# A decoder layer on one Trainium2 core: the expert stage computed for routed tokens only, on 128-slot pages, in place of all experts for all tokens

## The chip, the cores and the metric

One core of a Trainium2 chip runs the whole layer as one program. The metric is the time of one execution in device microseconds (us), the median of a few runs. The engines are PE (matrix products), DVE (vector), ACT (scalar functions), POOL (GpSimd) and SP (which only issues transfers). Each works through its own instruction queue in order; semaphores order the queues against each other. 128 x 512 means 128 partitions by 512 elements.

## The reference, cut to what matters

32 sequences of 128 tokens, width 128: 4096 tokens.

```python
x = layernorm(x + attn(x))            # causal linear attention, 16 heads of 8
x = layernorm(x + scan(x, ctx))       # an elementwise recurrence over the 128 positions
logits = x @ router_w.T + expert_bias             # 160 experts
top_w, top_idx = top_k(sigmoid(logits), 8)
top_w = 2.5 * top_w / (sum(top_w) + 1e-9)
combine[token, top_idx] = top_w                   # zero elsewhere
h1w = silu(einsum('th,eih->eti', x, w_gate)) * combine.T[:, :, None]   # 64 wide per expert
routed = einsum('eti,ehi->th', h1w, w_down)
x = layernorm(x + routed + silu(x @ w_gate_shared.T) @ w_down_shared.T)
```

## The kernel before, in words

The tokens go through in 8 tiles of 512 (4 sequences, `BT = 4`). For a tile, `front` computes attention, the recurrence, the router and the combine weights, and `experts_tile` computes the experts. **All 160 experts are applied to all tokens**: two experts at a time fill the 128 rows of PE, which gives 80 pairs, and with the shared expert 81 steps (`STEPS`). One step is, in this order: three products for the hidden layer (`first_products`, L851 to L853; the weights and the tokens are each split into a high and a low part, hence three), Silu on ACT (L477), the combine weights spread over the rows by a product with a selection matrix (`combine_rows`, L1016), a multiplication on DVE (L757), a rounded copy on ACT (L483), the difference on POOL (L389), and, five steps later (`LAG`), three products down (`second_products`, L851 to L853 again). The expert weights are streamed through a ring of four slots by SP, from a copy `split_experts` in memory that holds the two parts and is made while the first tile is computed (L498, L786, L337).

The order in every queue is written out by hand. Within one step, each engine first does its part of the experts of tile t, then step s of `front` for tile t+1: the constants `PROJECT_AT` to `COMBT_AT` say at which of the 81 steps each piece of `front` stands. So the attention and the routing of the next tile are spread thinly between the expert steps. Only for the first tile does `front` run by itself, ahead of all experts: that is the stretch from the start to about 105 us. The inverse square roots of the three norms are begun on DVE (`seed`) and iterated on POOL (`newton`). The last norm, of tile t-1, is spread the same way (`last_norm`). The tiles 1 to 6 run in a hardware loop of two tiles.

Of the kernel before, what the change touches and what calls it, by code (L numbers as in the profile page):

```python
# [6 lines left out]
ALU = mybir.AluOpType  # L21
ACT = mybir.ActivationFunctionType
F32 = mybir.dt.float32
F32R = mybir.dt.float32r
BF16 = mybir.dt.bfloat16
I32 = mybir.dt.int32

P = 128
SEQ = 128
# [5 lines left out]
NE, INTER = 160, 64  # L35
PAIRS = NE // 2
STEPS = PAIRS + 1
LAG = 5
CH = 4
NCH = PAIRS // CH  # L40
SLOTS = 4
ROUNDS = NCH // SLOTS
GE = 32
NG = NE // GE
EPS = 1e-5
MAGIC = 0x5F3759DF
HSLOTS = 6

PROJECT_AT = (2, 3, 5, 6)
ENERGY_AT = (20, 23, 27, 30)  # L50
HEADS_AT = (26, 33)

GATE_AT, ROPE_AT, QKT_AT = 9, 9, 14
GATED_AT = 35
RMS_AT, PRE1_AT, X1_AT = 39, 42, 47
X1T_AT, MIX_AT, XOT_AT = 49, 51, 57
PRE2_AT, X2_AT, X2T_AT = 58, 63, 65
XL_AT, LOGITS_AT, TOP_AT, COMBT_AT = 67, 69, 72, 80

TURN_AT, PRE3_AT, STATS3_AT, OUT_AT = 6, 8, 13, 19  # L60
# [3 lines left out]
HIGH_AT = (21, 22, 23, 24)  # L64
SPLIT_LEAD = 7

CHAIN = 26
OUT_CHAIN = 4


class Tile:


    def __init__(self, it, base):
        self.it, self.base = it, base

    def at(self, k, more=0):
        if self.it is None:
            return self.base * k + more
        return self.it * (2 * k) + (self.base * k + more)  # L80

    def after(self, n):
        return Tile(self.it, self.base + n)

    @property
    def par(self):
        return self.base % 2


def wait(eng, sem, value):  # L90

    if not isinstance(value, int) or value > 0:
        eng.wait_ge(sem, value)

# [5 lines left out]
        ("rw", NE), ("rbias", NE), ("wgs", INTER))  # L100


def build_program(nc, xT, xtok, cT, first, later, wg12, wds, sel, experts, out):
    tokens = xT.shape[1]
    TILES = tokens // N
    LOOPS = (TILES - 2) // 2
    assert TILES == 2 * LOOPS + 2

    with ExitStack() as ctx:
        def sb(name, shape, dt=F32):  # L110
            return ctx.enter_context(nc.sbuf_tensor(name, shape, dt))

        def sem(name):
            return ctx.enter_context(nc.semaphore(name))

        scratch = nc.dram_tensor("split_experts", [P, PAIRS, 4, P], F32, kind="Internal").ap()
# [11 lines left out]
        hmask_s, tm1_s, rw_f, rbias_s, wgs_f = (  # L128
            views["hmask"], views["tm1"], views["rw"], views["rbias"], views["wgs"])
        ln_w, ln_b, w_col, u_col = (views["cols"][:, k:k + 1] for k in range(4))  # L130
        wg12_s = sb("wg12_s", [HD, 2, P])
        wg_s = sb("wg_s", [P, P])
        wow_s = sb("wow_s", [P, P])
        wc_s = sb("wc_s", [P, 2, P])
        lnb_wide, attn_bias = sb("lnb_wide", [P, P]), sb("attn_bias", [P, P])
        exp_s = sb("exp_s", [P, 3])
        identb = sb("identb", [P, P], BF16)
        sel_s = sb("sel_s", [3 * GE, 16, P], BF16)
        decay_a, decay_b = sb("decay_a", [P, BT, SEQ]), sb("decay_b", [P, BT, SEQ])
        rwh, rwl = sb("rwh", [P, NE], F32R), sb("rwl", [P, NE], F32R)  # L140
        wgsh, wgsl = sb("wgsh", [P, INTER], F32R), sb("wgsl", [P, INTER], F32R)
        wds_f, wdsh, wdsl = sb("wds_f", [INTER, P]), sb("wdsh", [INTER, P], F32R), sb("wdsl", [INTER, P], F32R)
        ring = sb("ring", [P, SLOTS, CH, 4, P], F32R)

        raw = sb("raw", [P, 2, CH, 2, P])


        xT_s, xtok_s, cT_s = sb("xT_s", [P, N]), sb("xtok_s", [P, BT, P]), sb("cT_s", [P, BT, SEQ])
        qk = sb("qk", [P, BT, 2 * P])
        qkr = sb("qkr", [P, BT, 2 * P])  # L150
        v_tok = sb("v_tok", [P, BT, P])

        v_head = sb("v_head", [P, BT, NR * (P + HD)])
        kT, q_head = sb("kT", [P, N]), sb("q_head", [P, NR, N])
        q_late = sb("q_late", [P, BT, HALF])
        state = sb("state", [P, BT, P])
# [4 lines left out]
        x_bias = sb("x_bias", [P, BT, P])  # L161
        sums = sb("sums", [P, BT])
        pre1, x1 = sb("pre1", [P, BT, P]), sb("x1", [P, BT, P])
        ek, en = sb("ek", [P, BT, SEQ]), sb("en", [P, BT, SEQ])
        ekv, scan_a, scan_b = sb("ekv", [P, BT, SEQ]), sb("scan_a", [P, BT, SEQ]), sb("scan_b", [P, BT, SEQ])
        mix1, mix2, xo = sb("mix1", [P, BT, SEQ]), sb("mix2", [P, BT, SEQ]), sb("xo", [P, BT, SEQ])
        pre2 = sb("pre2", [P, BT, P])
        x2 = sb("x2", [P, 2, BT, P])
        xh, xl = sb("xh", [P, 2, N], F32R), sb("xl", [P, 2, N], F32R)
        logits, probs = sb("logits", [P, BT, NE]), sb("probs", [P, BT, NE])  # L170
        rest = sb("rest", [P, BT, NE])
        top8 = sb("top8", [P, BT, 8])
        norm8 = sb("norm8", [P, BT])
        parts = sb("parts", [P, BT, NG, 3, GE], BF16)
        combT = sb("combT", [3 * GE, 2, NG, N], BF16)
        carrier = sb("carrier", [P, 4])
        stats, mv = sb("stats", [P, BT, 6]), sb("mv", [P, BT, 2])
        nt = sb("nt", [P, 4, BT])


        act_s = sb("act_s", [P, 2, N])
        hw = sb("hw", [P, 3, N])
        hh, hl = sb("hh", [P, HSLOTS, N], F32R), sb("hl", [P, HSLOTS, N], F32R)
        y_out = sb("y_out", [P, BT, P])
        yT = gated
        ostats, omv, ont = sb("ostats", [P, BT, 6]), sb("omv", [P, BT, 2]), sb("ont", [P, 4, BT])

        ps_h = ctx.enter_context(nc.psum_tensor("ps_h", [P, 2, N], F32))
        ps_c = ctx.enter_context(nc.psum_tensor("ps_c", [P, 2, N], F32))
        ps_y = ctx.enter_context(nc.psum_tensor("ps_y", [P, N], F32))  # L190
        ps_f = ctx.enter_context(nc.psum_tensor("ps_f", [P, 3, N], F32))


        first_in, const_in, raw_in = sem("first_in"), sem("const_in"), [sem("raw_in0"), sem("raw_in1")]
        prep_mm, prep_step, exp_cols = sem("prep_mm"), sem("prep_step"), sem("exp_cols")
        prep_done, zeroed, split_hi, low_begun, split_done = (
            sem("prep_done"), sem("zeroed"), sem("split_hi"), sem("low_begun"), sem("split_done"))
        stored = [sem(f"stored{i}") for i in range(SLOTS)]

        x_in, x_bias_ready = sem("x_in"), sem("x_bias_ready")  # L200
        qkv_ready, silu_qk, v_copied = sem("qkv_ready"), sem("silu_qk"), sem("v_copied")
        gate_ready, gate_copied = sem("gate_ready"), sem("gate_copied")
        roped, kT_ready, kT_copied = sem("roped"), sem("kT_ready"), sem("kT_copied")
        qT_ready, q_act, q_dve = sem("qT_ready"), sem("q_act"), sem("q_dve")
        state_ready, state_masked = sem("state_ready"), sem("state_masked")
        energy_ready, energy_masked = sem("energy_ready"), sem("energy_masked")
        heads_done, gated_ready = sem("heads_done"), sem("gated_ready")
        proj_ready, squares, pre1_ready = sem("proj_ready"), sem("squares"), sem("pre1_ready")
        x1_ready, x1T_ready, exps = sem("x1_ready"), sem("x1T_ready"), sem("exps")
        xo_ready, xoT_ready, pre2_ready = sem("xo_ready"), sem("xoT_ready"), sem("pre2_ready")  # L210
# [902 lines left out]
```

## Time and profile before

| | |
|---|---|
| three runs | 1518.45, 1523.32, 1525.21 us; median 1523.32 |
| span of the profiled execution | 1521.0 us, first to last instruction; no time of its own beside the span is given |
| PE busy | 1318.2 us, 87% |
| POOL busy | 973.2 us, 64% |
| DVE, ACT busy | 924.4 us (61%), 843.7 us (55%) |
| chain that ended last | POOL 42%, issue 30%, PE 16%, DVE 8% |
| mean granted clock of PE | 0.941 of full speed |
| transfers | 190 MB, 125 GB/s over the span |

The busy share says how long an engine had work in hand; the chain says what the end of the program waited for, going back step by step. An engine that is busy for 64% and leads the chain is one on which others wait, over and over, for short times. "Issue" is time in which an engine waited for nothing that the profile shows. The granted clock is a share of 2.4 GHz; 0.50 is 1.2 GHz.

### The profile page before, as it was taken

What the parts mean: (1) busy time and instruction counts of PE and PEld (TensorE: products, weight loads), DVE (VectorE), ACT (ScalarE), POOL (GpSimd) and SP (SyncE); (2) the same over time, 40 slices, a digit from 0 to 9 for tenths busy, and PEclk for the clock granted to TensorE, in tenths of its full rate; (3) what the DMA queues carried; (4) which work ended last, traced back from release to release, by engine and by line L of the source; (5) the groups of instructions that cost most, each with busy time, mean ns of one, the idle gap of its engine ahead of it and who ended that gap; (6) DMA issues with size and microseconds to landing.
All of it is one profiled execution on the core that took longest, in us unless ns stands there. A gap on an engine that the chain in (4) does not pass through costs nothing.

```text
span 1521.0 us, 25857 instructions
## 1 busy us (share of the span) xinstructions
PE 1318.2 (87%) x7814; PEld 913.0 (60%) x7814; DVE 924.4 (61%) x1706; ACT 843.7 (55%) x1537; POOL 973.2 (64%) x1070
## 2 busy tenths in 40 slices
PE   5449976999889997989978998889988999789997
PEld 3236654666656675656656666566656667566675
DVE  3356557774576747656577655757466674774543
ACT  2035555664656655565555655556455655557664
POOL 2126677675666756656667666657567676667876
PEclk7568999999999998999999999999999999999999
DMA  5202553533334333433424343333333333344441
GB/s 174 90 21 84 167 166 127 197 114 119 115 119 148 125 125 108 143 113 119 139 88 155 111 146 111 112 134 115 129 125 132 122 136 115 107 139 139 157 158 59
DMA packets 31175, 190.29 MB, mean 125 GB/s; under 512 B 3464, under 2 KB 3536, under 8 KB 10448
## 3 DMA queue, kind: packets, MB, share of 16 engines
q1 hardware_dynamic: 31024, 188.51, 36.6%
q8 instruction: 67, 1.10, 0.3%
q14 instruction: 84, 0.69, 0.1%
HBM read 165.43 MB, written 23.07 MB: 124 GB/s over the span
## 4 chain that ended last, share of the span: by engine, by line
POOL 42%; issue 30%; PE 16%; DVE 8%; POOLq 1%; ACT 1%; DMA 1%; SPq 0%; DVEq 0%; ACTq 0%
POOL hl L389 36%; PE ps_h L851 2%; PE ps_h L853 2%; PE ps_h L852 2%; PE ps_y L851 2%; PE ps_c L1016 2%; PE ps_y L852 2%; PE ps_y L853 2%; DVE hw L757 1%; POOL nt L352 1%; POOL nt L350 1%; POOL nt L354 1%; PE ps_f L847 1%; POOL nt L356 1%; PE ps_f L922 1%
## 5 line engine op out<-in xcount | busy, mean ns | idle before, releaser
L389 POOL TENSOR_TENSOR hl<-hw,hh 128x512 fp32r<-128x512 f32 (+1 forms) x648 | 855.7, 1327 | 424.7 <-ACT hh L483 419.1
L757 DVE TENSOR_TENSOR hw<-act_s,ps_c 128x512 f32<-128x512 f32 x640 | 433.9, 684 | 477.3 <-PE ps_c L1016 390.1
L477 ACT ACTIVATE act_s<-ps_h 128x512 f32<-128x512 f32 (+1 forms) x648 | 384.8, 595 | 340.9 <-PE ps_h L853 332.2
L483 ACT ACTIVATE hh<-hw 128x512 fp32r<-128x512 f32 (+1 forms) x648 | 405.5, 626 | 221.2 <-DVE hw L757 216.5
L851 PE MATMUL ps_h<-xh,ring 128*128 128x512 f32 x640 | 377.3, 590 | 6.0 <-ACT act_s L477 3.3
L1016 PE MATMUL ps_c<-combT,sel_s 96*128 96x512 bf16 x640 | 254.9, 398 | 40.7 <-DVE hw L757 40.0
L851 PE MATMUL ps_y<-hh,ring 128*128 128x512 f32 x640 | 259.3, 405 | 1.6 <-POOL hl L389 1.5
L852 PE MATMUL ps_h<-xl,ring 128*128 128x512 f32 x640 | 259.4, 405 | 0.0
L852 PE MATMUL ps_y<-hl,ring 128*128 128x512 f32 x640 | 258.9, 404 | 0.0
L853 PE MATMUL ps_h<-xh,ring 128*128 128x512 f32 x640 | 258.4, 404 | 0.0
L853 PE MATMUL ps_y<-hh,ring 128*128 128x512 f32 x640 | 255.6, 399 | 0.0
L1016 PEld LDWEIGHTS ps_c<-combT,sel_s 96*128 96x128 bf16 x640 | 62.9, 98 | 227.7 <-issue 149.5
L851 PEld LDWEIGHTS ps_h<-xh,ring 128*128 128x128 f32 x640 | 130.6, 204 | 29.6 <-issue 14.0
L851 PEld LDWEIGHTS ps_y<-hh,ring 128*128 128x128 f32 x640 | 124.0, 194 | 33.8 <-POOL hl L389 2.9
L853 PEld LDWEIGHTS ps_h<-xh,ring 128*128 128x128 f32 x640 | 124.1, 194 | 31.0
L853 PEld LDWEIGHTS ps_y<-hh,ring 128*128 128x128 f32 x640 | 123.5, 193 | 30.9
L852 PEld LDWEIGHTS ps_y<-hl,ring 128*128 128x128 f32 x640 | 123.8, 193 | 29.0
L852 PEld LDWEIGHTS ps_h<-xl,ring 128*128 128x128 f32 x640 | 126.6, 198 | 18.8 <-issue 1.7
L847 PE MATMUL ps_f<-first_s,x 128*128 128x128 f32 x64 | 13.3, 342 | 71.8 <-DVE x L569 71.8
L569 DVE TENSOR_SCALAR x<-pre,mv,nt 128x128 f32<-128x128 f32 x64 | 59.8, 994 | 14.9 <-POOL nt L356 14.9
L847 PEld LDWEIGHTS ps_f<-first_s,x 128*128 128x128 f32 x64 | 8.5, 169 | 77.1 <-DVE x L569 77.1
L624 DVE TENSOR_TENSOR energy<-ps_f,later_s 128x512 f32<-128x512 f32 x64 | 43.4, 684 | 13.8 <-PE ps_f L922 7.5
(162 smaller groups left out, 1101.0 us busy)
## 6 DMA issues: line engine op xcount, KB each, us to landing
ring<-split_experts SPq DMA_DIRECT2D x140, 1024.0 KB, 4.9
split_experts<-ring SPq DMA_DIRECT2D x20, 1024.0 KB, 6.4
raw<-in_experts SPq DMA_DIRECT2D x20, 512.0 KB, 4.5
xT_s<-in_xT SPq DMA_DIRECT2D x8, 256.0 KB, 4.8
xtok_s<-in_xtok SPq DMA_DIRECT2D x8, 256.0 KB, 4.9
cT_s<-in_cT SPq DMA_DIRECT2D x8, 256.0 KB, 5.1
out<-y_out SPq DMA_DIRECT2D x8, 256.0 KB, 5.3
q_head<-in_sel SPq DMA_DIRECT2D x1, 768.0 KB, 11.3
```

What stands on the lines that cost most here:

```text
L350: last = pool.tensor_tensor(z, y, y, ALU.mult)
L389: pool.tensor_tensor(hl[0:rows, slot], hw[0:rows, (s - 1) % 3], hh[0:rows, slot].bitcast(F32), ALU.subtract).then_inc(hl_ready, 1)
L477: act.activation(act_s[0:rows, bank], ps_h[0:rows, bank], ACT.Silu).then_inc(act_ready, 1)
L483: act.activation(hh[0:rows, ring_at(t, s - 1, HSLOTS)], hw[0:rows, (s - 1) % 3], ACT.Copy).then_inc(hh_ready, 1)
L569: last = dve.tensor_scalar(dst[:, b], src[:, b], m[:, b, 0:1], tmp[:, 1, b:b + 1], ALU.subtract, ALU.mult)
L624: dve.tensor_tensor(energy[:, u % 2, k], ps_f[:, k].rearrange("p (h n) -> p h n", n=HALF), cmask_s[:].unsqueeze(1).to_broadcast([P, 8, HALF]),
L757: dve.tensor_tensor(hw[:, slot], act_s[:, bank], ps_c[:, bank], ALU.mult).then_inc(hw_ready, 1)
L847: return pe.transpose(dst, src, ident_ap)
L851: pe.matmul(dst, wh, mh, start=start, stop=False, skip_group_check=True)
L852: pe.matmul(dst, wh, ml, start=False, stop=False, skip_group_check=True)
L853: return pe.matmul(dst, wl, mh, start=False, stop=stop, skip_group_check=True)
L1016: pe.matmul(ps_c[:, (s + t.par) % 2], sel_s[:, q], combT[:, t.par, g], start=True, stop=True).then_inc(c_ready, 1)
```

## The change

The expert stage is taken out of the tile loop, and the program becomes three parts that follow each other.

**Part 1, `attention` and `routing`.** 9 rounds of 46 steps: in round r every queue interleaves, step by step, the attention of tile r with the routing of tile r-1. The roots are wholly on DVE (`rsqrt`, 13 small operations one after another), the copies of v and all of q_head on ACT. `routing` ends with a place for each of a token's 8 choices: pages of 128 slots belong to one expert, a running count by PE (`RANK_AT`, products with a triangle and with ones) and DVE (`STATE_AT`, `KEY_AT`) gives page and slot. POOL then writes each token's row to its 8 places in `x_pages` in memory, 32 indirect transfers of 128 rows a tile. `x_pages` is zeroed at the start: 26 transfers of 1 MB, issued by SP ahead of the second tile's loads. The shared expert and x2 go to `base`, which stays on chip.

**Part 2, the pages.** 416 pages, a fixed count (256 for the 32768 choices and one more for each of 160 experts), in 52 groups of 8. For each group: one load of its rows (512 KB), 8 loads of one expert's weights each (64 KB, address read from the table `owner_row` by `value_load`), 8 transposes, 8 products up, 16 down, Silu, copies, one store of 512 KB to `y_pages`. Half of the weight loads are issued in ACT's queue, the others in SP's. The matrices are single fp32 products, not split in three.

**Part 3, the collection.** 256 indirect transfers on POOL fetch each token's 8 rows; DVE adds them, weighted, to `base` and does the last norm.

The steps of a round, and the loop over rounds that PE, ACT and DVE share:

```diff
+PROJECT_AT = (1, 2, 3, 4)
+GATE_AT, ROPE_AT, QKT_AT = 7, 6, 12
+ENERGY_AT = (18, 21, 24, 27)
+HEADS_AT = (23, 30)
+GATED_AT = 32
+RMS_AT, PRE1_AT, X1_AT = 36, 38, 42
+ROUND = 46
+X1T_AT, MIX_AT, XOT_AT = 0, 2, 9
+PRE2_AT, X2_AT, X2T_AT = 10, 13, 14
+LOGITS_AT, TOP_AT, SHARED_AT = 16, 19, 18
+BASE_AT, RANK_AT, STATE_AT = 22, 23, 25
+KEY_AT, SCATTER_AT, WEIGHT_AT = 28, 31, 32
...
+            for r in range(TILES + 1):
+                for s in range(ROUND):
+                    if r >= 1:
+                        routing(r - 1, s)
+                    if r < TILES:
+                        attention(r, s)
```

SP's queue: zeroing, the loads of the tiles, then the pages (`span` is 16, `WS` and `XS` are 3):

```diff
+            for k in range(PAGES * P // (P * span)):
+                rows = x_pages[k * P * span:(k + 1) * P * span, :].rearrange("(p r) n -> p (r n)", p=P)
+                sp.dma_start(rows, got[:].rearrange("p a b n -> p (a b n)")[:, 0:span * P]).then_inc(pages_zero, 16)
+            for t in range(1, TILES):
+                sp.wait_ge(gate_ready, t)
+                sp.wait_ge(x_bias_ready, t)
+                if t >= 2:
+                    sp.wait_ge(xo_ready, t - 1)
+                load_tile(t)
...
+            for g in range(GROUPS):
+                if g >= XS:
+                    sp.wait_ge(turned, 2 * (g - XS + 1))
+                sp.dma_start(x_s[:, g % XS], paged(x_pages, g)).then_inc(page_in[g % XS], 16)
+                if g >= WS:
+                    sp.wait_ge(down_done, g - WS + 1)
+                for q in range(GP // 2):
+                    e = sp.value_load(owner_row[0:1, g * GP + q:g * GP + q + 1], min_val=0, max_val=NE - 1)
+                    sp.dma_start(w_s[:, g % WS, q], experts[bass.ds(e, 1)].rearrange("a p n -> (a p) n")
+                                 ).then_inc(w_in[g % WS], 16)
```

POOL's queue, part 1 and part 3:

```diff
+            def scatter(t):
+                pool.wait_ge(index_ready, t + 1)
...
+                for b in range(BT):
+                    for j in range(TOP):
+                        where = index[:, t * BT + b, j:j + 1]
+                        pool.indirect_dma_start(x_pages, bass.IndirectOffsetOnAxis(where, 0),
+                                                x2[:, t % 2, b], None).then_inc(scattered[t % 2], 16)
...
+            for c in range(CHUNKS):
+                if c >= GS:
+                    pool.wait_ge(summed, c - GS + 1)
+                for j in range(TOP):
+                    where = index[:, c, j:j + 1]
+                    pool.indirect_dma_start(got[:, c % GS, j], None, y_pages,
+                                            bass.IndirectOffsetOnAxis(where, 0)).then_inc(gathered[c % GS], 16)
```

ACT in part 2:

```diff
+            def pages_up(g):
+                for k in range(2):
+                    act.wait_ge(up_done, 2 * g + k + 1)
+                    for h in range(2):
+                        last = act.activation(ph[h * INTER:(h + 1) * INTER, g % 2, 4 * k:4 * k + 4],
+                                              page_h[k][0:INTER].rearrange("p (q n) -> p q n", q=4), ACT.Silu)
+                    last.then_inc(up_act, 1)
+            def pages_down(g):
+                act.wait_ge(down_done, g + 1)
...
+                act.activation(py[:, g % YS, :, INTER:P], page_y[g % 2][1].rearrange("p (q n) -> p q n", q=GP),
+                               ACT.Copy).then_inc(y_high, 1)
+                act.wait_ge(y_high, g + 1)
+                act.wait_ge(y_low, g + 1)
+                act.dma_start(paged(y_pages, g), py[:, g % YS]).then_inc(y_stored[g % YS], 16)
+            def later_weights(g):
+                for q in range(GP // 2, GP):
+                    e = act.value_load(owner_row[0:1, g * GP + q:g * GP + q + 1], min_val=0, max_val=NE - 1)
+                    act.dma_start(w_s[:, g % WS, q], experts[bass.ds(e, 1)].rearrange("a p n -> (a p) n")
+                                  ).then_inc(w_in[g % WS], 16)
...
+            for g in range(GROUPS + 1):
+                if g < GROUPS:
+                    pages_up(g)
+                if g >= 1:
+                    pages_down(g - 1)
+                    if g - 1 + WS < GROUPS:
+                        later_weights(g - 1 + WS)
```

PE in part 2 (8 transposes; 8 products; 16 products), and DVE in part 3:

```diff
+            for g in range(GROUPS + 2):
+                if g < GROUPS:
+                    pages_turn(g)
+                if 1 <= g <= GROUPS:
+                    pages_up(g - 1)
+                if g >= 2:
+                    pages_down(g - 2)
...
+            def collect(c):
+                own = base[:, c]
+                dve.wait_ge(gathered[c % GS], 16 * TOP * uses(c, GS))
+                for j in range(TOP):
+                    ins = dve.scalar_tensor_tensor(out=own, in0=got[:, c % GS, j], scalar=weights[:, c, j:j + 1], in1=own,
+                                                   op0=ALU.mult, op1=ALU.add)
```

Removed with it: `experts_tile` and its steps on all engines, `split_experts` and the splitting of the weights, the ring, the combine weights as a matrix (`parts`, `combT`, `sel`), the hardware loop.

## Rows read from the trace of the kernel before

**Rows 1.** The page: span, busy time of each engine with its share.

```profile
span 1521.0 us, 25857 instructions
PE 1318.2 (87%) x7814; PEld 913.0 (60%) x7814; DVE 924.4 (61%) x1706; ACT 843.7 (55%) x1537; POOL 973.2 (64%) x1070
```

**Rows 2.** The chain that ended last, share of the span by engine.

```profile
POOL 42%; issue 30%; PE 16%; DVE 8%; POOLq 1%; ACT 1%; DMA 1%; SPq 0%; DVEq 0%; ACTq 0%
```

**Rows 3.** Stretches: PE, PEld, DVE, ACT, POOL busy (count), PE clock, DMA share, GB/s.

```profile
28.00:52.30 24.30, 18.38 (x328) 11.98 (x328) 5.16 (x8) 2.11 (x2) 7.80 (x4) 0.50 0.71 261
52.30:69.80 17.50, 3.83 (x9) 2.57 (x9) 6.98 (x31) 2.54 (x9) 5.14 (x24) 0.60 0.00 0
69.80:87.40 17.60, 3.30 (x12) 2.10 (x12) 10.99 (x32) 1.15 (x3) 2.38 (x12) 0.50 0.13 45
87.40:101.30 13.90, 2.85 (x12) 2.63 (x13) 9.20 (x27) 1.26 (x2) 0.00 (x0) 0.50 0.00 0
200.00:1480.00 1280.00, 1154.90 (x6632) 801.58 (x6631) 810.28 (x1463) 747.19 (x1361) 866.74 (x942) 0.97 0.38 130
```

**Rows 4.** PE in order of time, first tile alone: start, us, line, instructions.

```profile
8.29 5.34 PE L864 MATMUL ps_f<-first_s,xT_s 128*128 128x384 f32 x8 [1.49 <-DMA cT_s<-in_cT]
21.93 1.94 PE L847 MATMUL ps_f<-first_s,qkr 128*128 128x128 f32 x8 [7.43 <-DVE qkr L608]
23.80 2.07 PE L883 MATMUL ps_f<-v_tok,qkr 64*128 64x128 f32 x8
28.02 1.98 PE L901 MATMUL ps_f<-q_head,kT 32*64 32x256 f32 x16 [2.15 <-DVE q_head L617]
```

**Rows 5.** DVE in order of time, first tile alone.

```profile
17.68 1.23 DVE L594 TENSOR_TENSOR qkr<-qk,later_s 128x1024 f32<-128x1024 f32 x1
57.52 0.17 DVE L550 TENSOR_SCALAR nt<-sums 128x4 f32<-128x4 f32 x1 [4.53 <-ACT mix L448]
57.72 0.17 DVE L551 TENSOR_SCALAR nt<-nt 128x4 int32<-128x4 int32 x1
61.97 1.12 DVE L642 SCALAR_TENSOR_TENSOR pre<-ps_f,nt,x_bias 128x128 f32<-128x128 f32 x4 [2.10 <-POOL nt L356]
64.57 0.17 DVE L550 TENSOR_SCALAR nt<-mv 128x4 f32<-128x4 f32 x1
68.58 1.11 DVE L569 TENSOR_SCALAR x<-pre,mv,nt 128x128 f32<-128x128 f32 x4 [3.36 <-POOL nt L356]
93.35 1.00 DVE L713 MAX8 top<-probs 128x8 f32<-128x160 f32 x4
```

**Rows 6.** One line on DVE, L569: shortest, median, longest ns, all tiles, then 60 to 90 us.

```profile
L569 DVE TENSOR_SCALAR x<-pre,mv,nt x64: 333/1294/1302, 68.6 to 1339.5; 128x128 f32<-128x128 f32 x64
L569 DVE TENSOR_SCALAR x<-pre,mv,nt x8: 339/342/346, 68.6 to 85.8; 128x128 f32<-128x128 f32 x8
```

**Rows 7.** PE in order of time at full clock, between expert steps.

```profile
329.92 1.06 PE L847 MATMUL ps_f<-first_s,qkr 128*128 128x128 f32 x8 [1.21 <-DVE qkr L608]
330.92 1.16 PE L883 MATMUL ps_f<-v_tok,qkr 64*128 64x128 f32 x8
```

**Rows 8.** Groups by line, shapes apart: busy us, mean ns.

```profile
L389 POOL TENSOR_TENSOR hl<-hw,hh 128x512 fp32r<-128x512 f32 x640 | 845.6, 1328 | 389.5 <-ACT hh L483 383.9 <-POOL nt L352 2.4 <-POOL ont L352 0.9
L488 ACT ACTIVATE gated<-ps_y 128x512 f32<-128x512 f32 x8 | 4.7, 589 | 2.4 <-PE ps_y L853 2.4
L477 ACT ACTIVATE act_s<-ps_h 64x512 f32<-64x512 f32 x8 | 4.7, 585 | 2.3 <-PE ps_h L853 2.3
```

**Rows 9.** SP's queue in order of time: issue of transfers, fixed address, then from registers.

```profile
2.48 0.43 SPq L249 DMA_DIRECT2D cT_s<-in_cT  x1
454.28 0.34 SPq L247 DMA_DIRECT2D xT_s<-in_xT  x1
454.82 0.34 SPq L248 DMA_DIRECT2D xtok_s<-in_xtok  x1
```

**Rows 10.** Page part 6: transfer, count, KB each, median us from issue to landing.

```profile
xT_s<-in_xT SPq DMA_DIRECT2D x8, 256.0 KB, 4.8
```

More of the change, by code:

```diff
@@ L319, in _ @@
+            for t in range(TILES):
+                sp.wait_ge(out_ready, t + 1)
+                sp.dma_start(out[:, t * BT:(t + 1) * BT, :], base[:, t * BT:(t + 1) * BT]).then_inc(out_stored, 16)
             sp.wait_ge(out_stored, 16 * TILES)
@@ L392, in experts_tile @@
-            def experts_tile(t, first=False, last=False):
-                for s in range(STEPS + 1):
-                    c, odd = divmod(s + SPLIT_LEAD - 3, CH)
-                    if first and not odd and SLOTS <= c < NCH:
-                        low_half(c)
-                    if s > 0:
-                        experts_step(t, s)
-                    if not first:
-                        last_root(t.after(-1), s)
-                    if not last:
-                        if s == 10:
-                            front(t.after(1))
-                        roots(t.after(1), s)
@@ L500, in experts_tile @@
-            def experts_tile(t, first=False, last=False):
-                for s in range(STEPS + 1):
-                    experts_step(t, s)
-                    if first and (s + SPLIT_LEAD - 1) % CH == 0 and SLOTS <= (s + SPLIT_LEAD - 1) // CH < NCH:
-                        high_half((s + SPLIT_LEAD - 1) // CH)
-                    if s == LAG - 1 and not first:
-                        copy_y(t.after(-1))
-                    if not last:
-                        front(t.after(1), s)
+                    act.wait_ge(x2T_ready, t + 1)
@@ L552, in seed @@
                 dve.tensor_scalar(a, a, -0.5, None, ALU.mult)
[L553 to L565 removed]
+                chain(dve.tensor_scalar(y.bitcast(I32), z.bitcast(I32), -1, MAGIC, ALU.mult, ALU.add), sem_)
@@ new lines, in rsqrt, with moments @@
+                for _ in range(3):
+                    chain(dve.tensor_tensor(z, y, y, ALU.mult), sem_)
+                    chain(dve.tensor_tensor(z, z, a, ALU.mult), sem_)
+                    chain(dve.scalar_tensor_tensor(out=y, in0=z, scalar=1.5, in1=y, op0=ALU.add, op1=ALU.mult), sem_)
+            def moments(src, st, m, sem_):
+                dve.tensor_copy(carrier[:, 0:1], src[:, 0, 0:1])
+                for b in range(BT):
+                    last = dve.bn_stats(st[:, b], src[:, b])
+                chain(last, sem_)
+                dve.tensor_copy(carrier[:, 0:1], st[:, 0, 0:1])
+                for b in range(BT):
+                    last = dve.bn_aggr(m[:, b], st[:, b])
+                chain(last, sem_)
@@ L820, in _ @@
+                if s == WEIGHT_AT + 1:
+                    for i in range(4):
+                        last = dve.tensor_scalar(owner_dump[0:TABLE_P, i], ends[0:TABLE_P, t % 2], pageid_s[0:TABLE_P, i:i + 1],
+                                                 0.0, ALU.is_le, ALU.add, accum_out=counts[0:TABLE_P, i, t:t + 1])
+                    after(last, step2)
+            def pk(ins):
+                chain(ins, prep_step)
             dve.wait_ge(first_in, 32)
@@ L829, in _ @@
             dve.wait_ge(prep_done, 1)
+            dve.wait_ge(const_in, 32)
+            pk(dve.tensor_copy(tri_b[:], tri_f))
             dve.wait_ge(zeroed, 4)
[L831 to L839 removed]
@@ L840, in _ @@
-            for s in range(STEPS):
-                last_norm(t, s)
+            for r in range(TILES + 1):
+                for s in range(ROUND):
+                    if r >= 1:
+                        routing(r - 1, s)
+                    if r < TILES:
+                        attention(r, s)
+            live = slice(0, TABLE_P)
+            settle(step2)
+            chain(dve.tensor_scalar(counts2[live], counts[live], NE - 0.5, -float(NE), ALU.is_ge, ALU.mult), step2)
+            chain(dve.tensor_tensor(counts[live], counts[live], counts2[live], ALU.add), step2)
```

1120 lines of the change are left out of this document (471 added, 649 removed).

## The prediction

> **What bounds the kernel now.** I read the page first: PE is busy for 87% of 1521.0 us [rows 1]. The chain comes next, and it names POOL (42%) and "issue" ahead of PE [rows 2]: the expert steps hand each other work PE, ACT, DVE, ACT, POOL, PE, and POOL's difference of 1.33 us is the longest hand in it [rows 8]. The windows show that this is one regime: from 200 to 1480 us PE is busy for 1155 of 1280 us at clock 0.97 [rows 3]. So nearly the whole time is 640 expert steps, and what runs beside them is hidden in them. The change takes all of them out. What it puts there has no cover left, so the sum is made anew, part by part, and not as a difference. The only stretch that shows attention and routing without cover is the first tile, up to 101 us, at clock 0.50 to 0.60 [rows 3]; part 1 is priced from it.
>
> **Part 1: nine rounds.** Attention alone takes 61.4 us before, from the first projection at 8.29 to the end of x1 at 69.7 [rows 4, 5]. Of this, 3.3 us was a wait for constants ahead of the rope at 17.68. The roots go from POOL to DVE: the first took 57.52 to 61.97, the second 64.57 to 68.58; now each is 13 small operations at 0.20 spacing, 2.6 us, which saves 3.2. That leaves 55 us. It starts at about 13 us, when the constants have landed: round 0 ends at **68**.
>
> A full round has the routing of the tile before in the same queues. I walk it in order of the steps, from x1 ready = 0, PE at 1.2 GHz, because in rows 3 PE was at half clock with these products even when busy for 18 of 24 us. ACT's exponentials and four projections with three copies each: 7.5. DVE, with seven operations of the recurrence woven into the rope: 13.3. Transposes of q and k and the state, 4.0 us [rows 4]: 17.4; meanwhile DVE does the routing's second norm, to 20. x2 transposed, logits, first energies (2.0, [rows 4]): 26.6. Now the routing stands ahead of the attention in DVE's queue: top 8, replace and index, 12 operations like those of which four take 1.0 [rows 5], hold back the second energy masking to 31. Second energies 33.2, RANK's 23 small products 36.5, heads and third energies 43.8, fourth 47.3. KEY and the index (some 18 operations on DVE of 0.2 to 0.5, 5 in all, estimated from the same rows) hold the last masking to 52; heads 57.5. That is energies and heads, 24.3 alone (the window from 28 us, [rows 3]), in 33. Gate, output products and squares: 62.8, as 52.3 to 57.5 before. Two roots (5.2), pre and norm (1.1 each), moments (1.4): 72. With hand-overs I take **74**. The bounds: 55, if all routing fell into attention's waits, and 96, if none did, with the routing alone at about 41 (17.6 + 13.9 us in rows 3, less 5 for the three bf16 parts, plus RANK, STATE, KEY and index at 15). Seven such rounds: **518**. The last round is routing alone to the index: **40**.
>
> One wait is new. The 26 zero transfers (27.3 MB) stand in SP's queue ahead of tile 1's loads. The steady stretch moved 130 GB/s at a DMA share of 0.38 [rows 3], so 342 at full share: 80 us, from 6 us on. Tile 1 lands at about 88 and was wanted at 69. Behind that wait stand all of PE's queue and with it round 1: **20**. Without the share's scaling (261 GB/s at 0.71 as measured) it is up to 40; with the loads slipping between, 0.
>
> Part 1 is 68 + 20 + 518 + 40 = **646**.
>
> **The scatter.** 32 indirect transfers a tile on POOL. No row shows one. Below, SP issues a plain transfer of 128 rows in 0.43 [rows 9]; above, a transfer from issue to landing takes 4.8 [rows 10], if each waited for the last. Between them POOL's own pass over 128 x 512 takes 1.33 [rows 8]. POOL has to read 128 places and write 128 pairs of addresses in a program, so I take a price near its pass, i = **1.1**. The scatters of a tile, 35 us, hide under the next round (until i = 2.3); those of the last tile are bare: 35 and 6 for landing and the first page, **41**. The Trainium skill (DMA: Bandwidth & Descriptors, Specifications) gives 1 us to the first byte for transfers from GpSimd against 0.6 from SP or ACT; i = 1.0 would make my sum 29 us less; no run here shows it.
>
> **Part 2: 52 groups.** ACT per group: four Silu of 64 x 512 at 0.585, a copy at 0.589 [rows 8], the store's issue 0.43 [rows 9], hand-overs 0.2: 3.5. Then four weight loads stand in its queue ahead of the next group's Silu. An issue from registers is 0.34 with 0.20 before the next [rows 9], 0.54 together. The value load itself is in no row: nothing at the low end, and at the high end a landing (4.8, [rows 10]). It reads one number and tests two bounds; four or five register steps at the 0.20 of rows 9 give 0.9. I take w = **1.4**. ACT: 3.5 + 5.6 = **9.1** a group. SP carries 0.43 + 5.6 = 6.0. If the two queues shut each other out while they issue, ten issues at 0.43 are 4.3, still covered. PE: 8 transposes, 8 products up and 16 down, each fp32 product two instructions (in rows 4 the four state products count x8): 56 instructions. Eight cost 1.0 to 1.1 us at full clock [rows 7] and 1.9 to 2.0 at half [rows 4]: 7.3 or 13.5. At half clock PE would be busy without a gap, and the window with such load ran at 0.97 [rows 3]; I take 7.3, covered. Transfers: 1.5 MB at 342 GB/s, 4.6, covered. DVE three copies, 2.1. So 52 x 9.1 = **473**, with 18 to fill and drain **491**. Bounds: with w = 0.54 ACT takes 5.7, PE's 7.3 decides, 398; with w = 3, 824; PE at half clock throughout, 720.
>
> **Part 3.** 256 gathers at 1.1 are 282. DVE's sums, 8 a chunk of at most 0.35 (the longest of such operations, rows 5: 1.12 for four, begun 0.26 apart), 2.8 against POOL's 8.8, are covered. Start 3, and at the end landing, eight sums, norm and store, 14: **299**. With i = 0.43 DVE decides: 160.
>
> Sum: 646 + 41 + 491 + 299 = 1477 in span. The span before, 1521.0, lies 2.3 below the median of the runs, so **1480** in device time against 1523.32. That is 43 us of gain on four prices I had to estimate. It is gone at i = 1.25, or w = 1.61, or rounds of 80 us.
>
> **Rivals.**
>
> *Indirect transfers are dear.* POOL is the bound of part 3 with nothing beside it, so each 0.1 costs 29 us (256 + 32 of them). At i = 1.7 the time is 1653. For it: nothing in the trace comes near POOL writing addresses row by row, and DVE and POOL do hold each other up: L569 takes 340 ns alone and 1294 beside POOL [rows 6]. If each gather is also held by one DVE sum of 0.3, 77 us more. The Trainium skill (SBUF — State Buffer, A bandwidth-pool intuition) says just this of transfers from GpSimd: 620 ns alone, 3100 beside a DVE copy, because the address writer is locked out. Against: in part 3 DVE works for 2.8 of 8.8 us. By those two figures alone the sum would be 1342 or at least 2056; the trace agrees on the lock, and shows nothing of the transfer.
>
> *Value loads are dear.* At w = 2.0, 52 x 2.4 = 125 more: 1605, slower. For it: they sit in ACT's queue, in order, with nothing behind which to hide; against: only register work is involved.
>
> *Rounds are longer.* 85 us a round gives 1557, slower; the walk shows four places where one queue holds back the other chain, and misses may add up. Against: its pieces all have rows.
>
> *All is cheaper.* i = 0.7 and w = 1.0 give 1480 - 115 - 83 = 1282; either alone, 1365 or 1397. For it: SP's 0.43 and 0.54 are the only measured issues.
>
> **How the numbers follow.** My forecast (1400 to 1560 with nothing far off) has 0.42; of it 0.25 lies below 1516, 0.07 within 0.5% of 1523.3, which is about what a measurement can tell, and 0.10 above. Cheaper: 0.26. Dear gathers 0.16, dear value loads 0.10, long rounds 0.06. Faster 0.51, same 0.07, slower 0.42. The likeliest is 1480 with a range of its own of 1400 to 1560; to leave out no more than 2 in 10 the range takes in most of the cheaper case and most of both dear ones: 1340 to 1660.
>
> **What would show it.** Right: rounds of 74 us with PE at 1.2 GHz; a hole of some 20 us after the first; POOL's issues 1.1 apart; pages at 9.1 a group with ACT without gaps between its queue's issues and Silu; part 3 with POOL the chain. Wrong: POOL's spacing over 1.25, weight loads over 1.6 apart, PE at 1.2 GHz through part 2 (13.5 a group, 230 us more), or a part 3 where DVE's sums take longer than eight gathers.

## Result and the profile after

The changed kernel takes 1409.59 us (median, 1406.91 to 1415.16) against 1520.88 us for the kernel before on the same chip: ratio 0.928, interval 0.926 to 0.929. That is 111 us faster; the forecast was 1480, a gain of 43, in a range of 1340 to 1660. Which of the nine rounds, the pages or the collection gave the other 68?

The page of the kernel after, its span and busy times (beside [rows 1]), then the chain (beside [rows 2]):

```profile
span 1408.4 us, 18862 instructions
PE 668.2 (47%) x6238; PEld 514.0 (36%) x6238; DVE 597.0 (42%) x2032; ACT 259.4 (18%) x537; POOL 519.7 (37%) x529
...
PE 21%; POOL 19%; DVE 17%; ACTq 12%; issue 11%; ACT 9%; SPq 5%; DMA 4%; POOLq 0%; DVEq 0%
```

PE's busy time is halved, and no engine is busy for half the span. The chain has no leader any more: each part has its own. So the parts are read one by one, in the stretches of the windows (columns as in [rows 3]): round 0 without its first 12 us, round 1, a later round, the last round up to its index, the last scatter, a piece of the pages, the collection.

```profile
12.00:63.50 51.50, 30.30 (x362) 19.47 (x361) 18.29 (x64) 9.31 (x28) 0.00 (x0) 0.62 1.01 425
63.50:143.70 80.20, 41.94 (x415) 27.70 (x415) 45.41 (x173) 13.09 (x34) 16.53 (x17) 0.59 0.22 83
417.20:485.50 68.30, 42.18 (x415) 27.45 (x415) 44.99 (x173) 12.80 (x34) 34.60 (x34) 0.57 0.14 43
553.80:590.40 36.60, 12.71 (x53) 7.69 (x53) 24.88 (x95) 3.71 (x6) 17.36 (x17) 0.55 0.10 30
590.40:635.40 45.00, 0.18 (x1) 0.21 (x2) 3.25 (x19) 0.00 (x0) 30.65 (x32) 0.50 0.25 78
720.00:800.00 80.00, 60.36 (x543) 53.73 (x542) 19.35 (x30) 26.58 (x45) 0.00 (x0) 0.81 0.61 190
1075.40:1408.40 333.00, 0.00 (x0) 0.00 (x0) 127.20 (x472) 0.00 (x0) 242.91 (x256) 0.50 0.22 57
```

Set against the terms of the forecast, in us (measured: the bounds of these windows; the stall is round 1 less a later round, 80.2 - 68.3):

| term | forecast | measured | difference |
|---|---|---|---|
| round 0 ends | 68 | 63.5 | -4.5 |
| stall behind the zeros | 20 | 11.9 | -8.1 |
| seven rounds | 7 x 74 = 518 | 478.4, 68.3 each | -39.6 |
| last round to its index | 40 | 36.6 | -3.4 |
| last scatter, first page | 41 | 45.0 | +4.0 |
| pages | 491 | 440.0 | -51.0 |
| collection | 299 | 333.0 | +34.0 |
| sum | 1477 | 1408.4 | -68.6 |

The rounds and the pages were priced too high, the indirect transfers too low. Where the prices are read:

POOL's scatters and gathers (shortest, median, longest ns, as in [rows 6]), then POOL in order of time in the bare scatter, where DVE has nothing to do, and in the collection:

```profile
L263 POOL DMA_INDIRECT x_pages<-x,index x256: 954/958/1884, 123.9 to 629.5; - x128
L279 POOL DMA_INDIRECT got<-y_pages,index x256: 940/944/1075, 1075.4 to 1395.1; - x128
```

```profile
623.23 0.96 POOL L263 DMA_INDIRECT x_pages<-x,index  x1 [0.30 <-issue]
624.50 0.96 POOL L263 DMA_INDIRECT x_pages<-x,index  x1 [0.30 <-issue]
...
1200.74 0.94 POOL L279 DMA_INDIRECT got<-y_pages,index  x1 [0.30 <-issue]
1201.99 0.94 POOL L279 DMA_INDIRECT got<-y_pages,index  x1 [0.30 <-issue]
```

An indirect transfer costs POOL 0.95 us and 0.30 until the next: 1.25 to 1.26. Some scatters in the rounds take longer, up to 1.88 us. One of them, and what DVE did meanwhile:

```profile
489.14 1.88 POOL L263 DMA_INDIRECT x_pages<-x,index  x1 [0.30 <-issue]
489.05 1.20 DVE L493 TENSOR_TENSOR_SCAN scan_a<-decay_a,ekv 128x512 f32<-128x512 f32 x1
```

ACT in order of time over one page group (8.90 us from store to store, a long one), and SP's queue beside it:

```profile
803.83 0.34 ACTq L363 DMA_DIRECT2D y_pages<-py  x1
804.87 4.76 ACTq L368 DMA_DIRECT2D w_s<-in_experts  x4
809.67 1.19 ACT L351 ACTIVATE q_head<-pa 64x512 f32<-64x512 f32 x2 [5.87 <-issue]
810.89 1.19 ACT L351 ACTIVATE q_head<-pb 64x512 f32<-64x512 f32 x2
812.10 0.60 ACT L359 ACTIVATE py<-pr 128x512 f32<-128x512 f32 x1
812.73 0.34 ACTq L363 DMA_DIRECT2D y_pages<-py  x1
```

```profile
808.60 3.60 SPq L232 DMA_DIRECT2D w_s<-in_experts  x4
812.24 0.43 SPq L227 DMA_DIRECT2D x_s<-x_pages  x1
```

ACT never rests between its queue's issues and its Silu, as forecast; the 0.70 us ahead of the first weight load belong to its value load. The page stores of all groups give the pace (the line's shortest, median, longest ns, then first and last start):

```profile
L363 ACTq DMA_DIRECT2D y_pages<-py x52: 326/338/374, 651.7 to 1072.5; - x52
```

51 groups in 420.8 us are 8.25 each. With the forecast's 3.5 us of other ACT work, a weight load is (8.25 - 3.5) / 4 = 1.19 us.

### The profile page after: what moved, and what is told of

The parts are those of the page before. It is cut to its first block, busy times and chain, and to the rows that moved or that the text cites. A ratio compares the mean times of both kernels' runs of the same rounds, so it can differ in the third digit from the quotient of the medians.

```text
span 1408.4 us, 18862 instructions
## 1 busy us (share of the span) xinstructions
PE 668.2 (47%) x6238; PEld 514.0 (36%) x6238; DVE 597.0 (42%) x2032; ACT 259.4 (18%) x537; POOL 519.7 (37%) x529
## 4 chain that ended last, share of the span: by engine, by line
PE 21%; POOL 19%; DVE 17%; ACTq 12%; issue 11%; ACT 9%; SPq 5%; DMA 4%; POOLq 0%; DVEq 0%
POOL got L279 17%; ACTq L367 7%; ACT q_head L351 5%; ACTq L368 5%; PE pa L762 4%; SPq L209 3%; PE pa L742 2%; POOL x_pages L263 2%; DVE energy L455 2%; PE pa L775 2%; DMA x_s<-x_pages 2%; ACT py L359 2%; DMA cT_s<-in_cT 2%; PE pb L801 1%; PE pa L857 1%
## 5 line engine op out<-in xcount | busy, mean ns | idle before, releaser
L279 POOL DMA_INDIRECT got<-y_pages,index x256 | 242.9, 949 | 522.6 <-DMA y_pages<-py 444.9
L263 POOL DMA_INDIRECT x_pages<-x,index x256 | 261.7, 1022 | 282.5 <-DVE index L602 206.9
L685 DVE SCALAR_TENSOR_TENSOR base<-got,weights,base 128x128 f32<-128x128 f32 x256 | 90.6, 354 | 202.1 <-DMA got<-y_pages,index 194.1
L847 PE MATMUL pa<-first_s,x_s 128*128 128x128 f32 x416 | 78.3, 350 | 121.3 <-DMA x_s<-x_pages 121.3
L665 DVE COPY energy<-pa 128x512 f32<-128x512 f32 x104 | 69.2, 687 | 126.5 <-PE pa L847 126.4
L847 PEld LDWEIGHTS pa<-first_s,x_s 128*128 128x128 f32 x416 | 61.8, 180 | 127.5 <-DMA x_s<-x_pages 72.3
L857 PE MATMUL pa<-energy,w_s 128*64 128x128 f32 x416 | 79.5, 353 | 41.9 <-DMA w_s<-in_experts 41.8
L857 PEld LDWEIGHTS pa<-energy,w_s 128*64 128x64 f32 x416 | 63.2, 181 | 56.7 <-DMA w_s<-in_experts 52.6
L857 PE MATMUL pb<-energy,w_s 128*64 128x128 f32 x416 | 71.6, 330 | 0.2
L762 PE MATMUL pa<-energy,v_head 64*32 64x64 f32 x2048 | 65.5, 311 | 0.7
L857 PEld LDWEIGHTS pb<-energy,w_s 128*64 128x64 f32 x416 | 63.6, 175 | 2.5 <-issue 1.9
```

Of the source, the lines that this page charges most:

```text
L263: pool.indirect_dma_start(x_pages, bass.IndirectOffsetOnAxis(where, 0), x2[:, t % 2, b], None).then_inc(scattered[t % 2], 16)
L279: pool.indirect_dma_start(got[:, c % GS, j], None, y_pages, bass.IndirectOffsetOnAxis(where, 0)).then_inc(gathered[c % GS], 16)
L685: ins = dve.scalar_tensor_tensor(out=own, in0=got[:, c % GS, j], scalar=weights[:, c, j:j + 1], in1=own, op0=ALU.mult, op1=ALU.add)
L762: last = pe.matmul(pa[32 * j:32 * j + 32, 2, n0:n0 + HALF], v_head[toks, b, r * P + 32 * j:r * P + 32 * j + 32], energy[toks, j // 2, j % ...
L847: last = pe.transpose(page_T[k][:, q * P:(q + 1) * P], x_s[:, g % XS, 4 * k + q], ident_s)
L857: last = pe.matmul(page_h[k][0:INTER, q * P:(q + 1) * P], w_s[:, g % WS, 4 * k + q, 0:INTER], pT[:, g % 2, 4 * k + q], start=True, stop=True)
```

## The experiments

In all of them the theory is that the sum's terms are real and separate: ACT's queue paces the pages, POOL's issues pace the collection, and the order of DVE's queue paces the rounds.

**All weight loads in SP's queue.**

```diff
-                for q in range(GP // 2):        # SP
+                for q in range(GP):
-                for q in range(GP // 2, GP):    # ACT
+                for q in range(GP, GP):
```

> All 8 weight loads of a group go into SP's queue, none into ACT's. Theory (the pages are paced by ACT's own queue: 3.4 us of its work and 4 loads at about 1.25 us, 8.4 a group): ACT falls to 3.4 us and SP, with 8 loads at 1.07 to 1.25 us and 0.43 for the rows, becomes the pace at 9.5 to 10.9 us a group, so part 2 takes 55 to 130 us more: 1465 to 1540 us. Rival (the loads' landing, or one shared issuer of transfers, sets the pace): the same issues in one queue, no change, 1400 to 1420 us. Rival (PE at a part of its clock sets the pace): no change either as long as SP stays under 8.4 us.

Measured: 1520.48 us, ratio to the kernel before 0.9997 (0.9978 to 1.0016). SP's queue, then the page stores (form as above):

```profile
803.72 9.43 SPq L232 DMA_DIRECT2D w_s<-in_experts  x8
```

```profile
L363 ACTq DMA_DIRECT2D y_pages<-py x52: 326/326/355, 667.4 to 1186.4; - x52
```

519.0 us for 51 groups are 10.2 each: 0.43 for the rows and eight loads at 1.2. The theory held. With all issues in one queue the program takes as long as the kernel before, so the 111 us of gain hang on the split; that the two times are so nearly equal is chance.

**The same loads from fixed addresses.** The weights of fixed experts are used in place of the routed ones.

```diff
-                    e = sp.value_load(owner_row[0:1, g * GP + q:g * GP + q + 1], min_val=0, max_val=NE - 1)
+                    e = (g * GP + q) * NE // PAGES
```

(on ACT likewise; the loads then name `experts[e:e + 1]`)

> The 8 weight loads of a group keep their queues, 4 in SP's and 4 in ACT's, but their addresses are fixed in the program (page number times 160 over 416) instead of loaded from the table, so the pages get other experts' weights than the routing asked for. Theory: the value load is most of the 1.25 us; ACT falls to 3.4 + 4 x 0.4 = 5.0 us, and PE (busy 6.2 us a group) becomes the pace at 6.2 to 7.3 us: 55 to 115 us less, 1295 to 1355 us. Rival (landing of the weights or the transfers as such set the pace): 8.4 us a group stays, 1400 to 1420 us.

Measured: 1338.84 us, one run. SP's queue, then the stores:

```profile
807.50 1.76 SPq L232 DMA_DIRECT2D w_s<-in_experts  x4
```

```profile
L363 ACTq DMA_DIRECT2D y_pages<-py x52: 326/354/369, 652.8 to 999.5; - x52
```

SP's four issues fall from 3.60 to 1.76 us, ACT's from 3.9 to 4.8 down to 2.4 to 2.9, and the groups are 6.80 apart, 1.45 less: 71 us in all. The theory held. On SP four issues have three steps between them, (3.60 - 0.34) / 3 = 1.09 us against 0.47: the value load with its bound tests is 0.62, rather more than half of a weight load's price.

**Five loads in SP's queue, three in ACT's.**

> 5 of the 8 weight loads in SP's queue, 3 in ACT's. Theory: ACT 3.4 + 3 x 1.25 = 7.2 us, SP 0.43 + 5 x 1.1 to 1.25 = 6 to 6.7 us, so 7.2 us a group, 1.2 us less than now: 45 to 65 us less, 1345 to 1365 us. Rival (PE at a part of its clock is the pace already): less than 15 us. Rival (SP's loads wait for the group before the last to be done and land too late when there are five of them): no gain or a loss of up to 20 us.

Measured: 1418.75 us, ratio 0.932 (0.929 to 0.935): no gain, 9 slower than four and four. The waits from 700 to 1000 us (waited for, us, times, longest), first of the changed kernel, then of this one:

```profile
ACT q_head L351 <- issue: 185.1, 34, 6.0
...
PE pa L847 <- DMA x_s<-x_pages: 45.4, 19, 4.3
```

```profile
ACT q_head L351 <- PE pa L857: 101.4, 18, 6.2
...
PE pa L847 <- DMA x_s<-x_pages: 87.6, 19, 5.5
...
ACT q_head L351 <- issue: 68.6, 16, 4.6
```

ACT is relieved, but now PE waits for rows. SP has only 0.43 + 5 x 1.2 = 6.4 us of work, yet the stores are 8.29 apart. The theory fell, and the rival that SP becomes the bound held, by its order and not by its work: the next group's rows stand in SP's queue behind five loads, and these behind `down_done`, the semaphore that says that an earlier group's products down are finished. So products down, weight loads, rows, products up make a loop. A new theory: rows issued ahead of the loads break it, and then ACT alone paces.

**Rows ahead of the loads**, with four and four, and with five and three.

```diff
+            load_rows(0)
             for g in range(GROUPS):
-                <rows of g>
+                if g + 1 < GROUPS:
+                    load_rows(g + 1)
                 if g >= WS:
                     sp.wait_ge(down_done, g - WS + 1)
```

> SP issues the rows of the next group ahead of this group's weight loads; 4 and 4 loads stay. New theory, from the run with 5 and 3: there are two limits to a group, ACT's queue (3.4 + 1.25 a load) and a loop over two groups (products down of one group done, SP's loads, then the rows' issue behind them 0.4, their landing 4.3, transposes, up and down 6). With 4 and 4 the loop gives 7.9 and ACT 8.4, so ACT decides and the rows ahead gain little: 8.2 to 8.4 a group, 1398 to 1410 us. Rival (the loop is already the pace): 7 to 7.6 a group, 1345 to 1375 us.

> The rows ahead as in the run before, and 5 weight loads in SP's queue, 3 in ACT's. New theory: without the rows behind five loads ACT's 3.4 + 3 x 1.2 = 7.0 us and SP's 0.4 + 5 x 1.1 + 0.7 = 6.8 us decide, 7.0 to 7.3 a group against 8.6 with 5 and 3 alone: 1340 to 1360 us. Rival (the loads themselves stand too late in SP's queue, or PE at part of its clock is the pace): 8.2 to 8.6 a group, 1400 to 1420 us.

Measured: 1404.61 us (ratio 0.925, 0.922 to 0.928) and 1353.72 us (0.892, 0.890 to 0.895). Both lie where the new theory has them. With four and four the groups are 8.14 apart; that alone shows little, since groups with the pages' program unchanged lie between 8.07 and 8.25 apart in the changed kernel and the other versions. With five and three they are 7.14 apart, ACT's 3.5 + 3 x 1.2 = 7.1, against 8.29 without the rows ahead: that shows the loop. ACT is then the pace for the most part: from 700 to 1000 us its Silu stood 33 times behind its own queue and 8 times waited for PE.

**The zeros issued behind tile 1's loads.**

```diff
             for t in range(1, TILES):
                 ...
                 load_tile(t)
+                if t == 1:
+                    <the 26 zero transfers>
```

> The 26 zero transfers are issued after the second tile's loads instead of ahead of them. Theory (round 1 is 12 us longer than the later rounds because its tile stands behind the zeros): round 1 falls from 80.2 to 68 or 69 us, 1395 to 1400 us in all. Rival (the zeros then delay the third tile or the first scatter by as much): no change, 1405 to 1415 us.

Measured: 1395.38 us (ratio 0.917, 0.915 to 0.920), 14 less. PE at the start of round 1, in the changed kernel and here:

```profile
77.20 5.26 PE L712 MATMUL pa<-first_s,xT_s 128*128 128x384 f32 x8 [12.66 <-DMA cT_s<-in_cT]
```

```profile
62.76 2.77 PE L713 MATMUL pa<-first_s,xT_s 128*128 128x384 f32 x4
```

The wait of 12.66 us is gone, and the time falls by about as much: the theory held, and nothing else waits in its place.

**Gathers of 64 rows.** Only half of each 128 rows is fetched, so the routed part of the other half is left out.

```diff
-                    where = index[:, c, j:j + 1]
-                    pool.indirect_dma_start(got[:, c % GS, j], None, y_pages,
+                    where = index[0:HALF, c, j:j + 1]
+                    pool.indirect_dma_start(got[0:HALF, c % GS, j], None, y_pages,
```

> Each gather of part 3 fetches 64 rows instead of 128; the routed part of half of the tokens is left out. Theory (POOL's price of an indirect transfer is by the row: reading places and writing addresses): the spacing falls from 1.25 us to about 0.75, part 3 from 336 to some 210 us, 1280 us in all. Rival (it is a price by the instruction, whatever the rows): 1.2 us, 1395 to 1410 us. Rival (DVE's sums hold POOL back): 1.25 stays, since the sums stay as they are.

Measured: 1397.73 us, one run. POOL in the collection:

```profile
1200.84 0.90 POOL L279 DMA_INDIRECT got<-y_pages,index  x1 [0.31 <-issue]
```

Half the rows save 0.05 of 1.25 us. The price is that of an instruction, hardly that of its rows; the theory fell, its rival held.

**Attention ahead of routing in each step**, on PE, ACT and DVE together, then on one engine at a time.

```diff
                 for s in range(ROUND):
-                    if r >= 1:
-                        routing(r - 1, s)
                     if r < TILES:
                         attention(r, s)
+                    if r >= 1:
+                        routing(r - 1, s)
```

> In each step of a round, PE, ACT and DVE do the attention's part before the routing's. Theory (as the walk had it: the round is the attention's chain of 52 us plus what the routing's operations hold back in DVE's queue, top 8 and KEY above all): the round falls from 68.3 us to 62 to 65, seven rounds, 1365 to 1390 us. Rival (the two are evenly woven and what the attention gains the routing loses): 66 to 70 us a round, 1395 to 1420 us.

> Attention ahead of routing in DVE's queue alone; PE and ACT as in the changed kernel. Theory (the order in DVE's queue costs the 63 us that attention first on all three cost: there DVE waited 42 us before the energy masks, 9.6 before the rope and 6.7 before the state in 275 us, against 22, 2.6 and 0, and routing's work stood behind these waits): rounds of 77 to 78, 1465 to 1475 us. Rival (PE's order does it): within 10 us of 1409.6. Rival (it takes the mismatch away only when all three queues have one order): slower than 1475.

> Attention ahead of routing in PE's queue alone. Theory (DVE's order does it): within 10 us of 1409.6. Rival (PE's order does it, because the logits and the ranks then stand behind heads that wait for DVE's masks): 1440 to 1475 us.

> Attention ahead of routing in ACT's queue alone. Theory (DVE's order does it): within 10 us of 1409.6. Rival (ACT's order does it, because the recurrence's exponentials, the first step of routing, then stand behind the copies of four projections): 1440 to 1475 us.

Measured: 1472.8 us for all three (ratio 0.969, 0.967 to 0.971), which is 63 slower than the changed kernel, and neither theory nor rival of that run had foreseen a loss; DVE alone 1465.65, PE alone 1433.26, ACT alone 1401.94 (one run each; ACT's 8 us lie in the pages, 8.07 a group, which the edit doesn't touch). A round, from one tile's first scatter to the next tile's, takes 68.4 us in the changed kernel, 78.2 with all three turned round, 77.1 with DVE, 72.3 with PE and 68.4 with ACT. Most of it is DVE's order, as the theory of the run with DVE alone had it. DVE's groups, their idle time last, in the changed kernel:

```profile
L455 DVE TENSOR_TENSOR energy<-pa,later_s 128x512 f32<-128x512 f32 x64 | 42.2, 683 | 51.7 <-PE pa L762 33.9 <-PE pa L742 17.8
L430 DVE TENSOR_TENSOR qkr<-qk,later_s 128x1024 f32<-128x1024 f32 x8 | 9.8, 1226 | 22.9 <-ACT v_head L296 22.9
...
L447 DVE TENSOR_TENSOR state<-pa,later_s 128x512 f32<-128x512 f32 x8 | 5.5, 683 | 4.0 <-PE pa L726 4.0
```

and with attention first on DVE alone:

```profile
L455 DVE TENSOR_TENSOR energy<-pa,later_s 128x512 f32<-128x512 f32 x64 | 43.4, 684 | 106.4 <-PE pa L762 69.8 <-PE pa L742 36.6
L430 DVE TENSOR_TENSOR qkr<-qk,later_s 128x1024 f32<-128x1024 f32 x8 | 9.8, 1225 | 35.4 <-ACT v_head L296 35.4
...
L447 DVE TENSOR_TENSOR state<-pa,later_s 128x512 f32<-128x512 f32 x8 | 5.5, 691 | 15.3 <-PE pa L726 15.3
```

These three waits grow from 79 to 157 us. Others shrink, that for the ranks from 19 to 3; DVE's waits in the rounds grow by 60 us together, and the time by 56. Attention's operations on DVE each wait for PE or ACT; with routing in front, its work fills the wait.

PE's order costs 24 us by itself, which neither theory nor rival had (within 10; 30 or more). DVE's waits up to 640 us (us, times, longest), first of the changed kernel, then with PE alone turned round:

```profile
DVE fresh_i L561 <- PE pr L821: 18.7, 8, 3.1
```

```profile
DVE fresh_i L561 <- PE pr L821: 53.0, 8, 7.4
DVE base L548 <- PE pb L809: 25.8, 7, 3.7
```

DVE, still at routing first, now waits for the ranks (`fresh_i`) and for the shared expert's products (`base`), which stand behind attention's in PE's queue: 60 us more, of which the shorter waits before the energy masks (52 us before, 18 now) give back 34. So the rival had the place, if not the size. The three orders do not add up, and how they interact inside a round stays open.

**All of it, with three queues.** Rows ahead, zeros later, and the eight loads as 3 on SP, 2 on ACT, 3 on POOL, whose queue is empty during the pages.

```diff
+            for g in range(GROUPS):                      # POOL, ahead of the collection
+                if g >= WS:
+                    pool.wait_ge(down_done, g - WS + 1)
+                for q in range(5, GP):
+                    e = pool.value_load(owner_row[0:1, g * GP + q:g * GP + q + 1], min_val=0, max_val=NE - 1)
+                    pool.dma_start(w_s[:, g % WS, q], experts[bass.ds(e, 1)].rearrange("a p n -> (a p) n")
+                                   ).then_inc(w_pool[g % WS], 16)
```

> The version that the runs so far point to: rows ahead of the loads in SP's queue, the zeros behind the second tile's loads, and the eight weight loads of a group spread as 3 in SP's queue, 2 in ACT's, 3 in POOL's, which has nothing else to do in part 2. Theory (a queue that issues its loads paces the groups, and with three queues none does): ACT then carries 3.4 for Silu, copy and store, 0.7 before the first issue and 2 x 1.25, 6.6; the pace is that of the run with fixed addresses, 7.0, so part 2 takes 364 where rows ahead with 5 and 3 takes about 381. With 14 for the zeros: 1354 - 17 - 14 = 1323 us, 1310 to 1335. Rival (issues on POOL are as dear as its indirect transfers, 1.25 and a value load of 0.8 more, or dearer): up to 2.3 each it is still covered, at 3.0 each POOL takes 9 a group, 104 more: about 1430. Rival (PE is the bound already in the 5 and 3 version): only the zeros count, 1340.

Measured: 1318.98 us, ratio to the kernel before 0.868 (0.866 to 0.871): faster than both kernels, and by 91 us than the changed one. Its stores, a stretch of its windows, and part 6 of its page (count, KB, median us to landing):

```profile
L379 ACTq DMA_DIRECT2D y_pages<-py x52: 326/338/368, 637.7 to 982.8; - x52
```

```profile
720.00:800.00 80.00, 65.70 (x623) 60.25 (x624) 20.92 (x33) 32.50 (x55) 18.39 (x35) 0.84 0.68 226
```

```profile
w_s<-in_experts POOLq DMA_DIRECT2D x156, 64.0 KB, 3.6
w_s<-in_experts SPq DMA_DIRECT2D x156, 64.0 KB, 3.1
w_s<-in_experts ACTq DMA_DIRECT2D x104, 64.0 KB, 3.4
```

6.77 a group, and PE is busy for 82% of the stretch. The theory held on the time, and no queue is full of issues any more: from 700 to 1000 us SP waits 111 us for products down, and ACT's Silu 136 us for PE. What paces the groups now was not isolated. The chain goes from products down through SP's loads, which need the slot that these free, and their landing (3.6 to 3.8 us) to the next products up. With fixed addresses (6.80) it went through the landing of the rows instead, so the near equality of the two is not one cause.

## Why the prediction was wrong

Its direction was right, and so was what each part is made of; what failed is the size of four terms. The pages (-51) and the rounds (-40) were priced 91 us too high, above all by the estimate for a value load and by a walk through the round that was late and then had hand-overs put on top; the indirect transfers were 38 too low. That the sum was off by no more than 68 us owes something to luck: terms too high by 107 us and too low by 38 partly cancel.

**Rounds of 74 us: 68.3.** The walk's stations on DVE, in the round that begins with x1 ready at 417.16:

```profile
428.06 1.22 DVE L444 TENSOR_TENSOR qkr<-qkr,energy 128x1024 f32<-128x1024 f32 x1
...
445.01 0.67 DVE L455 TENSOR_TENSOR energy<-pa,later_s 128x512 f32<-128x512 f32 x1
...
465.47 0.68 DVE L455 TENSOR_TENSOR energy<-pa,later_s 128x512 f32<-128x512 f32 x1
...
471.63 0.69 DVE L461 SCALAR_TENSOR_TENSOR gated<-gate,pa 128x512 f32<-128x512 f32 x1 [3.80 <-PE pa L762]
...
484.36 1.11 DVE L423 TENSOR_SCALAR x<-pre,mv,nt 128x128 f32<-128x128 f32 x4
```

Rope done at 12.1 (walk 13.3), second masking 28.5 (31), last masking 49.0 (52), heads 54.5 (57.5), x1 68.3 (72). The order and the main waits are the walk's; it was 1.2 us late at the rope, 2.5 at the second masking, 3 from the last masking on and 3.7 at the end. The other 2 are the hand-overs put on top. The walk came out late without them, so they were not needed; that the rows it was built from held theirs already is our reading. It also took routing ahead of attention on DVE for a hold-up, and the reversed order costs 56 us more. The granted clock of a round was 0.57, close to the 0.50 (1.2 GHz) that it assumed. Round 0 ended 4.5 us early, 2.2 of them because it started at 10.8 us and not at 13.

**Pages of 9.1 us: 8.25.** The structure held (ACT gapless, SP and PE covered). The weight load measured 1.19 us where 1.4 was taken: 51 x 4 x 0.21 = 43 of the 51 us. The rest is that the sum took 52 paces where 51 lie between 52 stores. The piece with a row, 0.54 for issue and gap, was near the 0.47 of SP's fixed loads; the estimate of 0.9 for the value load, which no row showed, was 0.3 above SP's 0.62. That is the step that failed. "SP 6.0, covered" was counted, not followed: its order of rows and loads already made PE wait 45 us in 300, and became the bound as soon as ACT was relieved. PE at 7.3 for a group was too high: it was busy for 60.36 of 80 us, 6.2 a group, at a clock of 0.81, and groups 6.8 apart exist.

**Stall of 20: 11.9.** From 12 to 63.5 us the zeros moved at 425 GB/s with all DMA engines busy, against the 342 that the scaled share had given, and PE had tile 1 at 77.2 us instead of 88.

**Indirect transfers at 1.1: 1.25.** At 0.15 a transfer that is 38 us in the collection, of which its start and end, priced too high, gave back 4, and 4 more in the last scatter. And 1.25 is the i at which the forecast's gain would have been gone; the other terms paid for it.

**The rivals.** The rival of dear gathers was right for 0.15 of the 0.6 us that it put on top. Its lock between DVE and POOL did not show in the collection, where it was priced: 1.26 with DVE idle, 1.25 with DVE busy for 127 of 333 us, the longest gather 1.08. In the rounds it did. Of the 224 scatters there 46 took more than 1.0 us, and all 20 above 1.3 us overlap the recurrence (L486 to L504) or the rope (L430, L444) on DVE; all eight beside the second scan (L493) are long. It cost 16 us of POOL's time, which had room. DVE itself was not slowed: the norm's line, 340 to 1294 ns in the kernel before [rows 6], takes 332 to 383 there. The Trainium skill (SBUF — State Buffer, A bandwidth-pool intuition) tells of 620 ns alone and 3100 beside a DVE copy. The trace agrees that a transfer from POOL can be held up beside DVE, and not on the sizes: 0.96 us alone and 1.88 at most, and nothing of note beside the collection's sums. No run here puts a large DVE copy beside an indirect transfer.

Value loads turned out cheaper, not dearer, and rounds shorter, not longer. The case nearest to the truth was one half of "all is cheaper", w = 1.0 alone, 1397; its other half, cheap transfers, was wrong in sign, and the rounds made up for it.

The split itself decided the sign: 111 us of gain with it, none without. The Trainium skill (DMA: Bandwidth & Descriptors, Issuing engines are not separate DMA queues) says that issuing from several engines saves only the sequencer's time, which is usually small beside the transfer. The runs agree on what is saved. Here it is not small: eight issues take 8.4 us in two queues (3.60 and 4.76) or 9.4 in one, and a group takes 6.8 where they are cheaper or spread over three, so that time is the bound.

## What to carry to other kernels

When a transfer's address is read from memory, count the issue as work of its queue: 1.1 to 1.2 us each here, against about 0.5 from a fixed address on SP. Spread such issues over every queue that has room, and look at what stands behind them: a queue with free time still paces a loop if the load that starts the next turn is issued last. In two chains woven into one queue, try the one whose steps rarely wait in front, so that it runs in the other's waits (on DVE that was worth 56 us here), and keep the same order in the queues that feed it; and price a walk from its rows once, without adding hand-overs that the rows contain.

## What the runs showed of the hardware

An indirect transfer on POOL costs 1.25 us for 128 rows and 1.20 for 64, from the issue of one to that of the next; beside DVE's recurrence up to 2.18. A plain 64 KB load with its address from memory costs POOL about what it costs SP (busy 0.53 us, begun 1.14 apart at best in the version with three queues, SP's 1.09); there it lands after 3.6 us against 3.1 from SP and 3.4 from ACT. The Trainium skill (DMA: Bandwidth & Descriptors, Specifications) has 1 us to the first byte for transfers from GpSimd and 0.6 from the others. The 0.5 over SP fits that 0.4 apart, the 0.2 over ACT less so. Writes of zeros from one buffer to memory ran at 425 GB/s, more than twice the 190 that the pages' reads and writes took together.
